# First attention: NF4 levels moved from the heads to the last output tiles of each group

## What was changed

On VectorE, the levels of the heads 1 to 3 go from 7, 8 and 7 to 5, 5 and 5: none stands behind a head's `attn_low` now, and one stands between `bias_and_max` and `normalize`. The eight tiles of the second pair take 3, 2, 2, 2, 2, 2, 1 and the last 2 levels, before 2, 2, 1, 1, 1, 1, 1 and none. On ScalarE two signs instead of four stand behind `attn_high` in each of the heads 1 to 3, ahead of the next head's exponentials; the six left over go to the end of the group.

```diff
@@ ScalarE
                     evacuate("k", h, 1, g)
                     nf4_signs(2 if h == 1 else 0)
                     attn_high(h - 1)
-                    nf4_signs(4)
+                    nf4_signs(2)
                 exps(3)
                 nf4_signs(1)
@@ VectorE
                 for h in (1, 2, 3):
                     if h > 1:
                         bias_and_max(h - 1)
+                        nf4_levels(1)
                         normalize(h - 1)
-                    nf4_levels(6 if h == 2 else 5)
+                    nf4_levels(5 if h == 1 else 4)
                     attn_low(h - 1)
-                    nf4_levels(2)
                 bias_and_max(3)
@@ VectorE, end of the group
                 for t in range(NB):
                     add_out(1, t)
-                    nf4_levels(2 if t < 2 else 1 if t < NB - 1 else N_NF - level[0])
+                    nf4_levels(3 if t == 0 else 2 if t < 6 else 1 if t < NB - 1 else N_NF - level[0])
```

## What the kernel has to compute

```python
# first attention: D=512, H=32 heads of DH=128, 128 queries and keys
x = rmsnorm(hidden_states, ln_weight)
h_q = (x @ w_q.T).reshape(b, lq, H, DH)
h_k = (key_value_states @ w_k.T).reshape(b, lk, H, DH)
h_v = (key_value_states @ w_v.T).reshape(b, lk, H, DH)
score = einsum('bqhd,bkhd->bhqk', h_q, h_k) + position_bias[None]
score = softmax(where(m, score, -inf)); score = where(m, score, 0.0)
attn = einsum('bhqk,bkhd->bqhd', score, h_v).reshape(b, lq, H * DH)
return hidden_states + attn @ w_out.T

# NF4 weights of the first feed-forward network, blocks of 64
absmax = max(abs(flat), axis=1)
normalized = flat / where(absmax == 0, 1.0, absmax)
bounds = (NF4_CODE[:-1] + NF4_CODE[1:]) * 0.5      # 15 bounds
idx = searchsorted(bounds, normalized)
return NF4_CODE[idx] * absmax
```

## Baseline

| | before |
|---|---|
| median of 3 runs | 1557.62 us (1555.91 to 1559.38) |
| the profiled execution | 1559.65 us, span 1557.7 us |
| TensorE (PE) busy | 1454.6 us, 93% |
| VectorE (DVE) busy | 1135.4 us, 73% |
| ScalarE (ACT) busy | 858.2 us, 55% |
| GpSimd (POOL) busy | 429.2 us, 28% |
| one level on VectorE (L199), page's mean | 793 ns |
| finish of a chunk (L205), at 494.61 us | 0.69 us |

### One profiled run, no edit

The page is one execution under the profiler, slowest core; times in us unless marked ns, Lnnn a source line. Parts: engine busy times, 40 slices in busy tenths (PEclk is TensorE's granted clock), DMA queues, the critical chain, the costliest instruction groups (busy, mean ns, idle before and its releaser), DMA issues. The chain is left out here.

```text
span 1557.7 us, 24646 instructions
## 1 busy us (share of the span) xinstructions
PE 1454.6 (93%) x7373; PEld 1212.8 (78%) x7374; DVE 1135.4 (73%) x1835; ACT 858.2 (55%) x2000; POOL 429.2 (28%) x408
## 2 busy tenths in 40 slices
PE   4779999999999999999999998999978999789998
PEld 3657887887888888888878887888766788578877
DVE  7587898889788887888987146685554888777733
ACT  5277477476676666674764342564324888233221
POOL 4323332333343143143333110000005555043300
PEclk8999999999999999999999999999999999989999
DMA  5411210310302212112112003110004442054201
GB/s 172 162 52 48 89 50 31 103 45 20 114 34 66 68 54 69 52 47 88 44 37 74 1 28 127 55 41 1 1 1 108 100 104 76 1 166 124 65 14 41
DMA packets 66138, 100.17 MB, mean 64 GB/s; under 512 B 8679, under 2 KB 33928, under 8 KB 65928
## 3 DMA queue, kind: packets, MB, share of 16 engines
q1 hardware_dynamic: 58300, 84.26, 17.3%
q0 software_dynamic: 2240, 7.34, 1.8%
q10 hardware_dynamic: 5548, 7.94, 1.4%
HBM read 84.62 MB, written 12.80 MB: 63 GB/s over the span
## 5 line engine op out<-in xcount | busy, mean ns | idle before, releaser
L199 DVE SCALAR_TENSOR_TENSOR ncode<-nsign,ncode 128x512 f32<-128x512 bf16 (+1 forms) x462 | 366.1, 793 | 61.2 <-ACT nsign L736 28.2
L736 ACT ACTIVATE nsign<-nnorm 128x512 bf16<-128x512 f32 x420 | 247.5, 626 | 51.6 <-DVE ncode L199 46.5
L668 POOL CAST qk_hi<-raw_qk 128x512 fp32r<-128x512 f32 x62 | 44.9, 724 | 369.3 <-PE pj L941 355.5
L744 ACT ACTIVATE prob<-prob,nmax 128x128 f32<-128x128 f32 x256 | 99.2, 389 | 50.2 <-DVE nmax L856 50.2
L939 PE MATMUL pj<-v_hi,cT_hi 128*128 128x512 f32 x264 | 104.3, 395 | 7.0 <-ACT V L701 7.0
L939 PE MATMUL pj<-cT_hi,qk_hi 128*128 128x512 f32 x256 | 105.9, 414 | 0.3 <-ACT V L701 0.2
L940 PE MATMUL pj<-v_lo,cT_hi 128*128 128x512 f32 x264 | 103.4, 392 | 0.0
L939 PE MATMUL pj<-xT_hi,qk_hi 128*128 128x512 f32 x256 | 101.3, 396 | 0.5 <-ACT V L701 0.5
L941 PE MATMUL pj<-cT_hi,qk_lo 128*128 128x512 f32 x256 | 101.8, 398 | 0.0
L940 PE MATMUL pj<-cT_lo,qk_hi 128*128 128x512 f32 x256 | 101.8, 397 | 0.0
L941 PE MATMUL pj<-v_hi,cT_lo 128*128 128x512 f32 x256 | 100.1, 391 | 0.0
(11 more groups left out here) (250 smaller groups left out, 3778.9 us busy)
## 6 DMA issues: line engine op xcount, KB each, us to landing
raw_qk<-in_wqk SPq DMA_DIRECT2D x31, 512.0 KB, 4.4
raw_o<-in_wo SPq DMA_DIRECT2D x32, 256.0 KB, 2.7
nraw<-in_nf_src POOLq DMA_DIRECT2D x28, 256.0 KB, 4.1
raw_v<-in_wv SPq DMA_DIRECT2D x28, 256.0 KB, 4.5
nf_dq<-nraw ACTq DMA_DIRECT2D x28, 256.0 KB, 2.8
raw<-nf_dq SPq DMA_DIRECT2D x22, 256.0 KB, 2.9
raw_first<-in_gq SPq DMA_DIRECT2D x18, 256.0 KB, 2.8
k1d_hi<-k_dram SPq DMA_DIRECT2D x32, 128.0 KB, 2.6
```

The source lines that it names most:

```text
L199: return dve.scalar_tensor_tensor(code, sign, float(NF4_CODE[k + 1]), code, op0=ALU.min, op1=ALU.max)
L668: pool.tensor_copy(dst, src).then_inc(s_whi, 1)
L736: act.activation(nsign[:, k % 4, :], nnorm[:, c % 2, :], ACT.Sign, bias=-nf4_threshold(lev)).then_inc(s_nsign, 1)
L744: e = act.activation(prob[:, h % 2, tile(b)], prob[:, h % 2, tile(b)], ACT.Exp, bias=nmax[:, h % 2, b:b + 1], accum_out=rsum[:, h % 2, b:b ...
```

## Measured

Change in run time: +1.9%.

| | before | after |
|---|---|---|
| median | 1558.05 us (1555.91 to 1559.38, 4 runs) | 1587.86 us (1586.81 to 1588.57, 4 runs) |
| span of the profiled execution | 1557.7 us | 1584.8 us |

The changed kernel is slower: the ratio is 1.0192, 95% interval 1.0174 to 1.021. The forecast was +13 us, the median moved by +29.8 us. The spans of the two profiled executions differ by 27.1 us, as the one before was the slowest of its four and the one after the fastest.

A forecast was written before the change was run, and what follows sets the result against it. TensorE was taken to bound the stage. +4.4 - 1.0 = +3.4 us in six groups, +20 us, less the first group's 1.4 + 1.0 and 0.5 a group, left about +14: predicted 1571 us, range 1551 to 1582.

The forecast's parts named there:

- Head 2's wait of 1.0 us a group: TensorE's wait at head 2's transposes, 0.84 us plus a small second half; the change should remove it in each group.
- The gain of the first group: First group, with no moved tail before it: gains 1.4 + 1.0 us.
- Seven levels and one finish more, two levels less: VectorE, second pair's first add to head 1's bias: 3.4 us of levels, 4.1 with finish, last add maybe 0.5 more.
- Some of head 1's second wait: Wait at the second half of head 1's transposes: some may go, 0.5 us a group.
- Head 1's transposes already wait, so all of it becomes TensorE's wait: At head 1's transposes: VectorE's whole lengthening, about 4.4 us a group, becomes TensorE's wait in six groups.
- The strongest way to the other side: VectorE's tail hides the extra levels, both heads' waits go, some 2.4 us in seven groups: 1541 us; any faster outcome 0.20.

## Review

### Why the direction was right and the size half of what came

The forecast was 1571 us, 13 us slower, in a range of 1551 to 1582 us; measured were 1587.9 us.

- The main cause is the one forecast. VectorE works without slack from the first add of the second pair's output tiles to head 1's bias in the next group, and TensorE can't transpose head 1's probabilities before that. The change put seven NF4 levels and a chunk's finish into this stretch and took two levels out of it; it grew from 51.44 to 57.54 us in the group followed here, and the group from 108.50 to 113.57 us (over all six groups a mean of 109.39 before and 114.38 after). With the seven levels put at the first pair's tiles instead, and the changed order of the heads kept, the kernel took 1557.1 us, as before the change.

- Head 2's wait of 1.0 us a group was to go: right. It is gone, and 6.10 - 1.02 = 5.08 us is the growth of this group. The gain of the first group, forecast as 2.4 us, came as 2.1 us.

- Seven levels and one finish more, two levels less, were to make the stretch about 4.4 us longer: this term is the failed step. It measured 6.1 us, 1.7 us more, in the group followed here. Its parts, forecast and measured between the same points (the parts add up to 4.6 us, of which the forecast's sum took 4.4):

| part of VectorE's stretch | forecast | measured |
|---|---|---|
| first add to head 0's bias: seven levels, a finish | +5.5 | 13.12 to 18.99 us, +5.9 |
| head 0's bias to the first level of the group | +0.5 | 6.52 to 7.20 us, +0.7 |
| first level to head 1's bias: two levels fewer | -1.4 | 31.80 to 31.35 us, -0.45 |

What failed in it: it priced the moved levels at 0.68 us, a time read where GpSimd stands still (the mean over the whole profile before was 0.79 us), and it left every other operation of the stretch at the length that it had before. But GpSimd splits weights beside this stretch, and after the change the splits fell on other and more operations. In the kernel before its last split (559 to 560.6 us) ran beside head 0's low part, which reads PSUM and took its 0.6 us undisturbed; after the change none of the four splits between the first level and head 1's bias ran beside it, and the seven levels of one chunk took 7.75 us instead of

```profile
546.02 6.59 DVE L199 SCALAR_TENSOR_TENSOR ncode<-nsign,ncode 128x512 f32<-128x512 bf16 x7
```

An estimate of what GpSimd adds is the sum, over one stretch, of each operation's length less the length of the same operation where GpSimd stands still (0.69 us for a level, a finish or the scaling of a chunk, 0.43 us for a chunk's first level, 0.17 us for the small products ahead of the scaling). It follows the stretch from kernel to kernel; in the last three VectorE's order is the same:

| kernel | VectorE's stretch | of it added beside GpSimd |
|---|---|---|
| before | 51.44 us | 5.2 us |
| changed | 57.54 us | 7.1 us |
| changed, signs moved away from the evacuations | 59.30 us | 8.9 us |
| changed, value splits narrowed to a sixteenth | 55.37 us | 5.0 us |

So 1.9 of the 6.1 us are GpSimd's, and the other 4.2 us are near the forecast of 4.4. With the value splits narrowed the kernel took 1564.2 us instead of 1587.9. The 2.2 us by which its stretch is shorter is not the share of the miss, as the kernel before was stretched beside these splits too; the kernel before was not run with them narrowed.

Two stretches of the changed kernel show the effect, VectorE's levels alone, the first without GpSimd and the second beside two of its splits (start:end, length, busy, levels in brackets, granted clock, DMA share, GB/s). Five levels take 3.8 us, but three take 4.4 us:

```profile
554.80:558.60 3.80, 3.38 (x5) 1.00 0.00 0
567.40:571.80 4.40, 4.13 (x3) 1.00 0.15 60
```

The Trainium skill, "SBUF — State Buffer", section "Who interferes with whom", has the rule for it: a VectorE instruction with two inputs in SBUF contends with a GpSimd instruction that reads SBUF, and one with at most one such input, outside the two-port modes, does not. By that rule, the trace agrees: the level and the normalization (two SBUF inputs) are stretched, the low part (one input in PSUM) is not.

- Some of head 1's second wait was to go, 0.5 us a group: it did not; it stayed 1.26 us, since one half of the normalization still ran beside GpSimd. This is 0.5 us of the miss, and with the term above 2.2 us. Over the six groups a group grew by 4.99 us in the mean, where the forecast had 3.4 less these 0.5: 2.1 us more in each, 13 of the 16 us. Most of the rest is the 2.7 us by which the medians differ more than the two traces.

- "Head 1's transposes already wait, so all of it becomes TensorE's wait" there: right in the amount, wrong in the place. Those waits are still 2.8 us; the 5.9 us more stand earlier, at the value banks and at head 0's weighing, because ScalarE empties the banks behind signs, and signs may be only four ahead of VectorE's levels. With the signs moved away from these places the early waits went and a single one of 8.03 us stood at head 1's transposes: one delay, shown at two places. That kernel was not faster but slower, 1597.8 us, since its stretch of VectorE was 59.30 us long. TensorE also worked for 5 us at the lower clock behind the long wait, but the part of a group outside the stretch took 56.7 us, in the changed kernel 56.8.

- The strongest way to the other side, slack of VectorE in the tail that would hide the extra levels, is ruled out: in the kernel before, moving only two levels from head 2 to the second pair's tiles made it 0.2% slower (1562.4 us, ratio 1.0021, interval 1.0007 to 1.0034), and the waits at head 1's transposes grew from 2.6 to 3.75 us.

### What to carry to other kernels

Before work of a half-idle engine is moved, follow that engine from its last real wait for the bottleneck to the next point where the bottleneck waits for it: a stretch with no slack is critical, whatever the engine's share (73% here), and each operation put into it costs the bottleneck. Idle time is worth what it holds under the load beside it: 2.66 us of idle time ahead of the second pair should hold almost four levels of 0.68 us, but three levels put there took 3.39 us beside GpSimd. The same goes for the work that stays: moving some of it changes what the rest runs beside. And when new waits show up, look for the chain behind them before they are mended: here they were the same delay at another place, and without them the kernel took 10 us more, because GpSimd's splits then fell on more of VectorE's operations.

### What the runs showed of the hardware

A level on VectorE, which has both inputs in SBUF, takes 0.69 us for 128 x 512 when GpSimd is idle, and 1.57 to 1.75 us where it runs mostly beside a GpSimd subtraction of the same size (two levels from 535.22 us of the changed kernel took 2.79 us, the first of them beside a cast); the two halves of a normalization took 2.37 us beside GpSimd and 1.3 us without it. A chunk's first level, with one input in SBUF, took 0.72 us beside a cast and 0.43 us without; whether it ran in a two-port mode no run here shows. The low part, which reads PSUM, kept its 0.6 us a half beside a split.

TensorE's clock fell behind waits that are short on the scale of the kernel. In the kernel before, a group in which the loads waited 1.34 and 1.26 us ahead of head 1's transposes went on at full clock, and the next group, with the same two waits, at a granted 0.74 over 6.5 us; these are the groups of 108.5 and 110.1 us (stretches of TensorE: start:end, length, busy, matmuls in brackets, granted clock, DMA share, GB/s):

```profile
459.50:464.40 4.90, 3.87 (x20) 1.00 0.00 0
...
568.00:574.50 6.50, 5.46 (x20) 0.74 0.00 0
```

Behind one wait of 8.03 us the granted share was 0.53 over 5 us, and 0.52 to 0.55 in the other groups of that kernel. With waits of 0.79 and 0.24 us, in the kernel with narrowed splits, it stayed at 1.00 in all six groups. So the same sum of waits may cost 1.6 us more when the clock falls behind it. The Trainium skill, "TensorE: Matmul & The Clock Gate", section "What's actually happening", says that the throttled state is the default and that activity releases it, with 1.2 and 2.4 GHz as the two levels; a granted share of 0.53 behind a pause agrees with the lower level, and 1.00 in busy stretches with the upper one. Why the clock falls in one of two groups with equal waits and not in the other stays open.
